# Flamingo block on Trainium2: the whole first cast of the probabilities on ScalarE, side pieces ahead of the values

## What was changed

The high half Phi is made whole on ScalarE, in one instruction at the end of its step; GpSimd's part and its semaphore are gone. The four lists of side pieces become three. Pieces of the list FIRST now come after the scores and before the values on TensorE, before exp on ScalarE, and before the low half on VectorE; those of LAST come after the values, and on ScalarE before Phi. Most queries and six folds are in FIRST now. The chain between the layers is placed anew, some folds go into other steps, and ScalarE's weight loads are issued ahead of exp. The context of batch row 1 is normalised one step earlier. In the second layer the two halves of PSUM that hold the scores change places, and the experts' banks with them.

```diff
 first(0, ("fold", 2))
-first(1, ("fold", 3))
-middle(1, ("Q", 0, 1))
-middle(2, ("W", 0))
-end(2, ("W", 1))
+first(1, ("Q", 0, 1))
+last(1, ("fold", 3))
+first(2, ("W", 0))
 for _k in range(3):
-    middle(3 + _k, ("X", 1, _k))
-middle(6, ("Q", 1, 0))
-for _k, _g in enumerate((6, 7, 8, 9, 12, 15, 21, 24)):
-    end(_g, ("fold", 4 + _k))
-middle(8, ("Q", 1, 1))
-for _b, _q in ((0, (14, 16, 19)), (1, (21, 22, 23))):
+    first(3 + _k, ("X", 1, _k))
+last(3, ("W", 1))
+last(5, ("fold", 4))
+first(6, ("Q", 1, 0))
+last(6, ("fold", 5))
+first(7, ("fold", 6))
+first(8, ("Q", 1, 1))
+first(9, ("fold", 7))
+for _n, _g in ((8, 15), (9, 23), (10, 25), (11, 27)):
+    first(_g, ("fold", _n))
+for _b, _q in ((0, (14, 16, 21)), (1, (22, 24, 26))):
     _s = JOBS[_b].first + JOBS[_b].T + 3
-    first(_s, ("O", _b))
-    end(_s, ("stats", _b, PRE_FFN), ("apply", _b, PRE_FFN))
-    first(_s + 1, ("T", _b, PRE_FFN))
-    middle(_s + 1, ("F", _b))
-    end(_s + 1, ("tanh", _b))
-    early(_s + 2, ("ffn", _b), ("stats", _b, PRE_L1))
-    end(_s + 2, ("apply", _b, PRE_L1))
-    first(_s + 3, ("T", _b, PRE_L1))
-    middle(_s + 3, ("Q", B + _b, 0))
+    first(_s, ("O", _b), ("stats", _b, PRE_FFN), ("apply", _b, PRE_FFN))
+    last(_s, ("T", _b, PRE_FFN))
+    first(_s + 1, ("F", _b))
+    last(_s + 1, ("tanh", _b), ("ffn", _b), ("stats", _b, PRE_L1))
+    early(_s + 2, ("apply", _b, PRE_L1))
+    first(_s + 2, ("T", _b, PRE_L1))
+    first(_s + 3, ("Q", B + _b, 0))
     for _k, _g in enumerate(_q):
-        middle(_g, ("Q", B + _b, _k + 1))
+        first(_g, ("Q", B + _b, _k + 1))
 _s = JOBS[2].first + JOBS[2].T + 3
-first(_s, ("O", 2))
-early(_s + 1, ("stats", 0, PRE_MOE), ("apply", 0, PRE_MOE))
-end(_s + 1, ("T", 0, PRE_MOE))
-middle(_s + 2, ("H", 0))
-early(_s + 3, ("stats", 0, MOE_IN))
-end(_s + 3, ("apply", 0, MOE_IN))
-first(_s + 4, ("T", 0, MOE_IN))
-middle(_s + 4, ("R", 0))
+first(_s, ("O", 2), ("stats", 0, PRE_MOE), ("apply", 0, PRE_MOE))
+last(_s, ("T", 0, PRE_MOE))
+first(_s + 1, ("H", 0))
+last(_s + 1, ("stats", 0, MOE_IN))
+early(_s + 2, ("apply", 0, MOE_IN))
+first(_s + 2, ("T", 0, MOE_IN))
+first(_s + 3, ("R", 0))
 for _part in range(3):
-    early(_s + 5 + _part, ("rank", 0, _part))
-early(_s + 7, ("exps", 0, 0), ("exps", 0, 1))
-early(_s + 8, ("route", 0))
+    last(_s + 4 + _part, ("rank", 0, _part))
+last(_s + 6, ("exps", 0, 0), ("exps", 0, 1))
+last(_s + 8, ("route", 0))
 
 
...
-    return FIRST[g] + EARLY[g] + MIDDLE[g] + END[g]
+    return EARLY[g] + FIRST[g] + LAST[g]
...
-    POOL_WORK[_k + 1] += [("ctx_norm", _k)]
+    POOL_WORK[_k] += [("ctx_norm", _k)]
...
-    bank = (2 * n + part) % 3 * 2 if job.lat else n % 2 * 3
+    bank = (2 * n + part) % 3 * 2 if job.lat else (n + 1) % 2 * 3
...
-        down_banks = [banks[:NQ, 4 + n, 0:C] for n in range(3)]
+        down_banks = [banks[:NQ, n, 0:C] for n in (1, 2, 6)]
+        gu_banks = [[banks[:, n, :] for n in pair] for pair in ((3, 4), (5, 0))]
...
-            def prob_hi(n):
-
-                h, r, cols = n % 2, ROWS_OF[n], slice(HALF, TILES[n][0].keys)
-                pool.wait_ge(S["rinv_ready"], n + 1)
-                if n >= 2:
-                    pool.wait_ge(S[f"pt_hi{(n - 2) % SLOTS}"], 16 * ((n - 2) // SLOTS + 1))
-                    pool.wait_ge(S["lo_ready"], n - 1)
-                g_.tensor_scalar(Phi[:r, h, cols], prob[:r, h, cols], rinv[:r, h:h + 1], None, ALU.mult).then_inc(S["hi_pool"], 1)
...
-                prob_hi(g)
...
-                        pe.wait_ge(S["exp_done"], PART[g - 1])
+                        pe.wait_ge(S["exp_done"], max(PART[g - 1], 2 * JOBS[B].first - 1))
...
                 for e in FIRST[g]:
-                    piece(e)
+                    if e[0] in PIECE_KINDS:
+                        piece(e)
                 if 3 <= g:
                     values(g - 3)
-                for e in MIDDLE[g] + END[g]:
+                for e in LAST[g]:
...
             def prob_hi(n):
 
-                h, r = n % 2, ROWS_OF[n]
+                h, r, keys = n % 2, ROWS_OF[n], TILES[n][0].keys
                 act.wait_ge(S["rinv_ready"], n + 1)
                 if n >= 2:
                     act.wait_ge(S[f"pt_hi{(n - 2) % SLOTS}"], 16 * ((n - 2) // SLOTS + 1))
                     act.wait_ge(S["lo_ready"], n - 1)
-                fn(Phi[:r, h, 0:HALF], prob[:r, h, 0:HALF], ACT.Copy, scale=rinv[:r, h:h + 1]).then_inc(S["hi_act"], 1)
+                fn(Phi[:r, h, 0:keys], prob[:r, h, 0:keys], ACT.Copy, scale=rinv[:r, h:h + 1]).then_inc(S["hi_ready"], 1)
...
             def step(g):
                 for e in FIRST[g]:
-                    piece(e)
+                    if e[0] in PIECE_KINDS:
+                        piece(e)
                 if g < NT:
+                    for kind, *args in ACT_WORK[g]:
+                        loads[kind](*args)
                     r, h, job = ROWS_OF[g], g % 2, TILES[g][0]
                     act.wait_ge(S["negm_ready"], g + 1)
                     if g >= 2:
...
                            accum_out=lsum[:r, h, part:part + 1]).then_inc(S["exp_done"], 1)
                 if 0 <= g - 3:
                     turned_values(g - 3)
-                if g < NT:
-                    prob_hi(g)
-                    for kind, *args in ACT_WORK[g]:
-                        loads[kind](*args)
-                for e in MIDDLE[g] + END[g]:
+                for e in LAST[g]:
                     if e[0] in PIECE_KINDS:
                         piece(e)
                     else:
                         late(e)
+                if g < NT:
+                    prob_hi(g)
...
             def step(g):
+                for e in EARLY[g]:
+                    event(e)
                 if g < NT:
...
+                for e in FIRST[g]:
+                    event(e)
                 if 1 <= g <= NT:
                     prob_lo(g - 1)
                 if g < NT:
                     rinv_of(g)
-                for e in FIRST[g] + EARLY[g]:
-                    event(e)
```

More of the change, by code:

```diff
@@ L42 @@
 LATC = slice(NK, NK + NQ)
-HALF = 832
 SLOTS = 3
@@ L86, with early @@
 PROLOGUE = [("T", 0, LATENTS), ("Q", 0, 0), ("T", 1, LATENTS)]
+EARLY = [[] for _ in range(STEPS)]
 FIRST = [[] for _ in range(STEPS)]
-EARLY = [[] for _ in range(STEPS)]
-MIDDLE = [[] for _ in range(STEPS)]
-END = [[] for _ in range(STEPS)]
+LAST = [[] for _ in range(STEPS)]
+def early(step, *events):
+    EARLY[step].extend(events)
 def first(step, *events):
     FIRST[step].extend(events)
[L97 to L102, removed]
@@ L105, in end, with last @@
-def end(step, *events):
-    END[step].extend(events)
+def last(step, *events):
+    LAST[step].extend(events)
 first(0, ("fold", 2))
-first(1, ("fold", 3))
-middle(1, ("Q", 0, 1))
-middle(2, ("W", 0))
-end(2, ("W", 1))
+first(1, ("Q", 0, 1))
+last(1, ("fold", 3))
+first(2, ("W", 0))
 for _k in range(3):
-    middle(3 + _k, ("X", 1, _k))
-middle(6, ("Q", 1, 0))
-for _k, _g in enumerate((6, 7, 8, 9, 12, 15, 21, 24)):
-    end(_g, ("fold", 4 + _k))
-middle(8, ("Q", 1, 1))
-for _b, _q in ((0, (14, 16, 19)), (1, (21, 22, 23))):
-    _s = JOBS[_b].first + JOBS[_b].T + 3
-    first(_s, ("O", _b))
-    end(_s, ("stats", _b, PRE_FFN), ("apply", _b, PRE_FFN))
-    first(_s + 1, ("T", _b, PRE_FFN))
-    middle(_s + 1, ("F", _b))
-    end(_s + 1, ("tanh", _b))
-    early(_s + 2, ("ffn", _b), ("stats", _b, PRE_L1))
-    end(_s + 2, ("apply", _b, PRE_L1))
-    first(_s + 3, ("T", _b, PRE_L1))
-    middle(_s + 3, ("Q", B + _b, 0))
+    first(3 + _k, ("X", 1, _k))
@@ L327, in flamingo_core @@
             lat_shift_ready xt_turned xt_hi nmr_ready xt_ready lat_split rows_turned0 rows_turned1 x_rows xt_done0 xt_done1
-            score_ready max_ready negm_ready exp_done sum_ready hi_act hi_pool lo_ready pt_hi0 pt_hi1 pt_hi2 pt_lo0 pt_lo1 pt_lo2 rinv_ready v_ready zt_done
+            score_ready max_ready negm_ready exp_done sum_ready hi_ready lo_ready pt_hi0 pt_hi1 pt_hi2 pt_lo0 pt_lo1 pt_lo2 rinv_ready v_ready zt_done
             ffn_tanh h_split route_ready route_exp gate_ready out_sq out_gain w_split
@@ L403, in turn_prob @@
                     sp.wait_ge(S["piece_done"], PIECE["fold", 3] + 1)
-                for rows, cols, ready, name in ((Phi, PThi, ("hi_act", "hi_pool"), "pt_hi"), (Plo, PTlo, ("lo_ready",), "pt_lo")):
-                    for s in ready:
-                        sp.wait_ge(S[s], n + 1)
+                for rows, cols, ready, name in ((Phi, PThi, "hi_ready", "pt_hi"), (Plo, PTlo, "lo_ready", "pt_lo")):
+                    sp.wait_ge(S[ready], n + 1)
                     out = cols[slot][:, 0:kts * r].rearrange("p (t q) -> p t q", q=r)
@@ L683, in gate_up @@
                         for f in range(FT):
-                            out = banks[:, 2 * (u % 2) + w, f * NQ:(f + 1) * NQ]
+                            out = gu_banks[u % 2][w][:, f * NQ:(f + 1) * NQ]
                             wh, wl = (v[:, e, w, f * P:(f + 1) * P] for v in (wThi, wTlo))
@@ L875, in gate_up @@
```

(11 more changed lines are left out.)

## What the kernel has to compute

```python
x = x + tanh(g_xattn[0]) * xattn0(ctx, layernorm(x))       # 8 heads; keys: 1444 of ctx and the 100 latents
x = x + tanh(g_ffn[0])   * tanh(layernorm(x) @ W @ A1 @ A2 + bias)
x = x + tanh(g_xattn[1]) * xattn1(layernorm(x), ctx)       # 16 heads; keys: 1444 of ctx
x = x + tanh(g_ffn[1])   * moe(layernorm(x))               # 8 experts, top 2, all experts computed
# attention: sim = einsum(q, k) * scale; attn = softmax(sim); out = einsum(attn, v) @ Wout
```

## Baseline

| | before |
|---|---|
| time, median of 3 | 338.85 us (337.18 to 339.96) |
| profiled execution | 336.96 us |
| its span, slowest core | 335.2 us (all cores 326.6 to 335.2) |
| PE / DVE / POOL / ACT busy | 271.6 / 228.6 / 203.9 / 162.5 us |
| chain that ended last, by engine | PE 26%, POOL 25%, DVE 21%, issue 11%, ACT 8%, DMA 6% |

### Its profile

One profiled execution on the slowest core, in us unless ns is written; L12 is line 12 of the kernel. 1 busy time (PEld: TensorE's weight loads), 2 busy tenths in 40 slices (PEclk: granted clock), 3 DMA queues, 4 the chain that ended last, 5 costly groups with the idle time before them and its releaser, 6 DMA issues.

```text
span 335.2 us, 7205 instructions; the slowest of 8 cores (326.6 to 335.2 us)
## 1 busy us (share of the span) xinstructions
PE 271.6 (81%) x2838; PEld 207.6 (62%) x2838; DVE 228.6 (68%) x423; ACT 162.5 (48%) x329; POOL 203.9 (61%) x193
## 2 busy tenths in 40 slices
PE   6795399569799589979696998779395987899994
PEld 5653176448477366767464875648174655789993
DVE  3759767728398545887742887767477599647995
ACT  1455444536266443535434456444334445644684
POOL 5309942222269962777944459999958699302534
PEclk9589589959799857979967999999787899999999
DMA  7996696767669992678977569999968697910000
GB/s 167 342 235 130 130 168 140 124 127 82 137 100 197 212 254 60 131 114 144 232 172 162 128 137 186 183 170 185 193 121 177 125 178 148 157 25 0 5 3 12
DMA packets 139899, 47.71 MB, mean 142 GB/s; under 512 B 134942, under 2 KB 135514, under 8 KB 139738
## 3 DMA queue, kind: packets, MB, share of 16 engines
q1 hardware_dynamic: 135594, 38.96, 63.1%
q10 hardware_dynamic: 4272, 8.30, 9.5%
HBM read 13.56 MB, written 0.10 MB: 41 GB/s over the span
## 4 chain that ended last, share of the span: by engine, by line
PE 26%; POOL 25%; DVE 21%; issue 11%; ACT 8%; DMA 6%; ACTq 0%; POOLq 0%; DVEq 0%; SPq 0%
POOL Phi L538 10%; DVE Plo L1065 8%; POOL space L487 5%; POOL space L488 5%; PE banks L632 4%; PE banks L633 3%; PE banks L634 3%; DVE mx L1088 3%; DMA pt_first<-Phi 3%; DMA first_raw<-in_ctx_main 3%; PE banks L654 3%; PE banks L656 2%; PE banks L655 2%; PE banks L589 2%; PE banks L558 2%
## 5 line engine op out<-in xcount | busy, mean ns | idle before, releaser
L538 POOL TENSOR_SCALAR Phi<-prob,rinv 128x612 f16<-128x612 f32 (+3 forms) x40 | 76.1, 1901 | 84.3 <-DVE rinv L1078 80.0
L853 ACT ACTIVATE prob<-banks,negm 128x772 f32<-128x772 f32 (+3 forms) x54 | 63.1, 1170 | 83.6 <-DVE negm L1090 53.0
L1065 DVE SCALAR_TENSOR_TENSOR Plo<-prob,rinv,Phi 128x1444 f16<-128x1444 f32 (+3 forms) x40 | 79.1, 1977 | 12.0 <-POOL Phi L538 6.2
L654 PE MATMUL banks<-pt_first,Xhi 128*128 128x128 f16 (+3 forms) x334 | 59.3, 223 | 7.1 <-DMA pt_first<-Plo 4.1
L656 PE MATMUL banks<-pt_first,Xlo 128*128 128x128 f16 (+3 forms) x334 | 59.1, 222 | 0.0
L655 PE MATMUL banks<-pt_first,Xhi 128*128 128x128 f16 (+3 forms) x334 | 59.1, 222 | 0.0
L1090 DVE TENSOR_REDUCE negm<-banks 128x1 f32<-128x1444 f32 (+1 forms) x26 | 43.0, 1654 | 22.4 <-PE banks L634 22.2
L632 PE MATMUL banks<-XThi,QThi 128*128 128x512 f16 (+4 forms) x134 | 52.6, 392 | 4.2 <-ACT prob L853 3.0
L633 PE MATMUL banks<-XTlo,QThi 128*128 128x512 f16 (+4 forms) x134 | 52.0, 388 | 0.0
L840 ACT ACTIVATE Phi<-prob,rinv 128x832 f16<-128x832 f32 (+2 forms) x40 | 39.5, 987 | 25.7 <-DVE rinv L1078 25.7
L634 PE MATMUL banks<-XThi,QTlo 128*128 128x512 f16 (+4 forms) x134 | 51.4, 384 | 0.0
(11 more groups left out here) (155 smaller groups left out, 572.7 us busy)
## 6 DMA issues: line engine op xcount, KB each, us to landing
wraw<-in_experts ACTq DMA_DIRECT2D x24, 256.0 KB, 3.4
wraw<-in_folds SPq DMA_DIRECT2D x1, 2048.0 KB, 14.4
first_raw<-in_ctx_main ACTq DMA_DIRECT2D x2, 704.0 KB
wraw<-in_folds SPq DMA_DIRECT2D x2, 512.0 KB, 9.2
rest_params<-in_rest_params SPq DMA_DIRECT2D x1, 708.0 KB, 16.5
space<-in_ctx_main SPq DMA_DIRECT2D x1, 704.0 KB
first_raw<-in_ctx_main ACTq DMA_DIRECT2D x2, 256.0 KB, 6.1
pt_first<-Phi SPq DMA_TRANSPOSE x27, 3.8
```

Of the source, the lines that this page charges most:

```text
L538: g_.tensor_scalar(Phi[:r, h, cols], prob[:r, h, cols], rinv[:r, h:h + 1], None, ALU.mult).then_inc(S["hi_pool"], 1)
L654: mm(out, Xhi[:k, b, kt, :], ph, start=(kt == 0), stop=False)
L853: fn(prob[:r, h, key:key + width], flat[:r, base:base + width], ACT.Exp, bias=negm[:r, h:h + 1], accum_out=lsum[:r, h, part:part + 1]).the ...
L1065: v.scalar_tensor_tensor(out=Plo[:r, h, cols], in0=prob[:r, h, cols], scalar=rinv[:r, h:h + 1], in1=Phi[:r, h, cols], op0=ALU.mult, op1=AL ...
```

## A guess before measuring

It took GpSimd's queue in the steps that split expert weights as the bound. 15 to 18 us from those steps plus perhaps 5 us from pieces, less about 9 us, net about 12 us: 327 us, 318 to 336 in 8 of 10 cases.

## On the chip

Faster: a run takes 12.9% less time than it did.

| | before | after |
|---|---|---|
| time, median of 4 | 338.75 us (337.18 to 339.96) | 294.77 us (293.64 to 296.25) |
| ratio | | 0.871, 95% interval 0.861 to 0.880 |
| span of the profiled core | 335.2 us | 294.5 us |
| first to last 1/sum (tile 0 to tile 39) | 25.16 to 288.35 us | 24.31 to 247.06 us |
| from there to the end | 46.9 us | 47.4 us |

The change takes 44 us off the median. In the two profiled spans, which differ by 40.7 us, the gain lies between tile 0 and tile 39: 263.2 us before, 222.8 us after. The start and the experts' tail each change by less than 1 us.

What follows compares the result with a forecast made beforehand.

Steps and rivals of the forecast that it cites:

- pieces out of TensorE's way give perhaps 5 us: Side pieces on TensorE: query casts no longer stand between its values and the next scores, a gain of perhaps 5 us.
- 0.5 us casts that get out of the way: Query pieces: casts leave the path from values to next scores, but each costs VectorE some 0.5 us ahead of Plo.
- The 9 us to be given back: ScalarE and VectorE: pieces placed ahead of Phi and Plo, and a fuller ScalarE, lose about 9 us of the gain.
- the forecast 1.65: ScalarE's Phi grows from 0.99 us for 832 columns to about 1.65 us for 1444, estimated by width.
- The bound that it named: Steps that split expert weights: GpSimd's queue, busy 28.66 of 30 us, sets 5.6 us from one Phi to the next.
- the forecast 15 to 18 us: Gain from Phi leaving GpSimd: about 22 steps with a split fall from 5.6 us towards 4.8 us.
- The cap of 4.8 us by full DMA engines: Split steps stop near 4.8 us, not 4.3, because DMA engines are 94% busy with transposes and weight blocks.
- The other way: Pieces ahead of exp, Phi and Plo make ScalarE and VectorE wait, nothing gained: 345 us; slower by over 1% had 0.09.

## Afterwards

### Why the prediction was wrong

Some words first. Phi and Plo are the high and the low float16 half of a tile's probabilities, made from exp and 1/sum. "The cast" is the making of Phi. The side bank is the one PSUM bank that all side pieces (folds, queries and the chains between the layers) share. The steps with a split are those in which GpSimd also splits a block of the expert weights.

**The main cause: the side pieces were worth 21 to 32 us, not 5.** The step of the prediction that failed is its term "pieces out of TensorE's way give perhaps 5 us". Putting the queries, folds, context pieces and small weights at their new places, and nothing else, took the kernel from 336.1 to 315.0 us, 21.0 us; with the whole cast already on ScalarE they are worth 32.1 us (328.2 to 296.1 us). What matters in it is when the side bank is emptied. With pieces and cast both moved, TensorE's order kept new, and only the emptying put back behind exp, Phi, Plo and 1/sum, the kernel took 333.5 us instead of 296.1: undoing that one part costs about 37 us of the 40. The prediction counted 0.5 us casts that get out of the way. It did not follow the chain: the query waits for 1/sum and for Phi, the next piece waits for the bank, and the next scores stand behind that piece. In one such step before, TensorE stood still for 5.10 us. Over the whole span the pieces behind a query waited 14.6 us for it to leave the bank, and 3.1 us in the changed kernel.

**The clock enlarged it.** After the wait of 5.10 us TensorE ran at the lower of its two levels: a 512-column product took 0.63 us instead of 0.38, a fold 2.07 us instead of 1.16. The granted clock in that stretch of 8 us was 0.58 before and 1.00 after. Over the whole span the median of the cores rose from about 0.91 to 0.96, and TensorE's busy time for the same products fell from 271.6 to 251.6 us. The prediction priced no clock at all. No run separates the clock from the waits.

**The 9 us to be given back did not come.** Pieces ahead of Plo and a fuller ScalarE were to cost 9 us. Plo waited 1.5 us in all over its 24 full tiles of the second layer, against 9.0 before. VectorE's idle time ahead of the maximum of these tiles is 30.8 us, and TensorE's scores, not ScalarE, end nearly all of it. The whole cast took 1.50 us, a little under the forecast 1.65, and runs beside the next maximum of 1.66 us.

**The bound that it named was real, but its size is partly luck.** The prediction said that GpSimd's queue sets the pace of the steps with a split, 5.6 us from one Phi to the next. With only the side pieces placed anew, eight steps in a row stayed at 5.6 us, and GpSimd had 45% of the chain that ended last. With the cast moved as well the kernel took 296.1 us instead of 315.0; these 19.0 us are close to the forecast 15 to 18 us. But the forecast took some 22 steps from 5.6 towards 4.8 us. In the kernel before only 8 of the 24 steps from tile 15 to tile 39 took 5.5 to 5.7 us; their mean was 6.3 us. The eight steps at 5.6 us fell to a mean of 5.1 us, 3.7 us in all, and most of the cast's gain came in the steps around them.

**The cap of 4.8 us by full DMA engines was not there.** The prediction held the split steps at 4.8 us, since the DMA engines were 94% busy. In the changed kernel 10 of the 24 steps from tile 15 to tile 39 took less than that, though their mean is 5.2 us. One with GpSimd at splits throughout, a weight load and a transpose issued in it took 3.92 us. Timelines of VectorE, of GpSimd and of all engines in it, from one 1/sum to the next:

```profile
220.55 0.16 DVE L1064 RECIPROCAL rinv<-lall 128x1 f32<-128x1 f32 x1
...
224.47 0.16 DVE L1064 RECIPROCAL rinv<-lall 128x1 f32<-128x1 f32 x1
...
222.13 0.62 POOL L481 TENSOR_SCALAR wraw<-wraw 128x512 f32<-128x512 f32 x1
222.82 1.94 POOL L482 CAST space<-wraw 128x512 f16<-128x512 f32 x1
...
220.75 0.35 ACTq L815 DMA_DIRECT2D wraw<-in_experts  x1
...
222.32 2.88 SPq L403 DMA_TRANSPOSE pt_first<-Phi  x1
```

The DMA share reached 1.07 from 200 to 230 us and 1.18 from 68 to 76 us, so 0.94 was no ceiling. Leaving out 20 of the 24 weight loads left the time ratio to the kernel before at 0.872, against 0.871 with them. The Trainium skill (Perfetto Trace Analysis, Identifying the Most-Contended Engine) says that occupancy over 16 DMA engines misleads; a share above 1.00 agrees with that. What the transposes cost is open: transposes of Plo make up 10% of the changed kernel's chain that ended last.

**Two limits, one behind the other.** The cast alone gave 7.9 us, the pieces alone 21.0 us, both 40.0 us on the same chip. Each part alone uncovers the other's limit. The cast alone gained 15.1 us from tile 15 to tile 39, but lost 7.5 us from tile 0 to 15, most of it before the first split: 120.2 us instead of 112.7. In the step looked at there, its 1.58 us instead of 0.99 stands ahead of the emptying of the bank. With the bank emptied ahead of exp, the same cast costs next to nothing there (98.2 us with it, 97.7 us without).

**The rest of the change** (the chains between the layers above all) carries nothing that the runs resolve. Without it the kernel took 296.1 us, ratio 0.883 (0.878 to 0.888), against 0.871 (0.861 to 0.880) for the whole change on another chip; the profiled spans are 294.4 and 294.5 us. A gain of about 1% is possible; this stays open.

**The other way.** The prediction also priced the case that pieces ahead of exp, Phi and Plo make ScalarE and VectorE wait, at 345 us. Its sum does not come out: 1 us in 25 steps, with nothing gained, is about 364 us from 338.85. The runs show no such loss: the same pieces in front gave 21.0 us.

### What to carry to other kernels

When small work shares one buffer with a long chain on other engines, empty the buffer first: the cost of emptying late was here not the copy of 0.5 us but everything that queued behind the next use of the buffer, and the lower clock at which TensorE then worked. Price such a piece by following the chain of its buffer from filling to next filling, not by its busy time. Where two engines each set the pace in turn, try both remedies together before judging either.

### What was not expected of the hardware

GpSimd's split and VectorE's low half Plo hold each other up. Before, GpSimd's cast of a 128x512 block took 1.91 us while VectorE's Plo ran from 158.74 to 160.53 us; in the changed kernel the same cast took 0.61 us at 108.16 us, with VectorE idle. The kernel before, timeline of VectorE:

```profile
158.74 1.79 DVE L1065 SCALAR_TENSOR_TENSOR Plo<-prob,rinv,Phi 128x1444 f16<-128x1444 f32 x1
```

In the kernel before the cast runs from 159.09 to 161.00 us: it ends some 0.5 us after Plo, as if it had waited for it. The changed kernel, timeline of GpSimd:

```profile
108.16 0.61 POOL L482 CAST space<-wraw 128x512 f16<-128x512 f32 x1
```

It goes the other way too. One Plo that began 0.35 us after a GpSimd product took 2.32 us; another, which began ahead of a GpSimd cast, took 1.71 us, and there the cast took 1.94 us. The changed kernel, timelines of VectorE and GpSimd:

```profile
222.57 1.71 DVE L1051 SCALAR_TENSOR_TENSOR Plo<-prob,rinv,Phi 128x1444 f16<-128x1444 f32 x1
...
227.75 2.32 DVE L1051 SCALAR_TENSOR_TENSOR Plo<-prob,rinv,Phi 128x1444 f16<-128x1444 f32 x1
...
227.40 1.15 POOL L483 TENSOR_TENSOR space<-wraw,space 128x512 f16<-128x512 f32 x1
```

The Trainium skill (SBUF — State Buffer, Who interferes with whom) says that a VectorE instruction with two inputs in SBUF contends with a GpSimd instruction that reads SBUF, over a pair of ports that is an exclusive lock. These rows agree with that: whichever began second took longer. Taking Phi off GpSimd also shortened VectorE's Plo: over the 24 full tiles of the second layer it took 1.97 us on average before, 1.83 us after, 1.81 us with the cast alone moved and 1.93 us with the pieces alone moved.
